# Hashed attention: an earlier score section, a later key layout, and the row normalisation on another engine

## What was changed

The hash, the key and value projection and the scoring of units move from four and three sections ahead of a sequence's queries to three and two; the stage has one section less. The bucket sums move from two sections ahead to one. The turning, copying and layout of bucket keys move from step 0 of the section after the sums to the end of the step that turns the sums (step 3), directly ahead of the section that uses them. On TensorE, the turning of the attention result and the weighing go ahead of the query and key scores; on VectorE the bucket copy goes ahead of the query maxima. The normalisation moves from VectorE to ScalarE, as scale times x plus an offset; GpSimd makes the offset with two small multiplications.

```diff
     UNITS, PROBS, VALUES, KEYS = 6, 3, 4, 3
-    sections = [(n, step) for n in range(-4, SEQS + 5) for step in range(4)]
+    sections = [(n, step) for n in range(-3, SEQS + 5) for step in range(4)]
     is_seq = lambda n: 0 <= n < SEQS
...
     turn_at = {(2 * g + 4, 3): g for g in range(groups)}
-    hash_at = lambda n, step: n + 4 if step == 2 and is_seq(n + 4) else None
-    kv_at = lambda n, step: group_at(n + 4) if step == (3 if n == -4 else 0) else None
-    FILL = 12
+    hash_at = lambda n, step: n + 3 if step == 2 and is_seq(n + 3) else None
+    kv_at = lambda n, step: group_at(n + 3) if step == (3 if n == -3 else 0) else None
+    FILL = 8
     unit_bank = lambda unit: 2 if unit < FILL and unit % 2 else U_BANK
     project_at = lambda n, step: group_at(n + 1) if step == 0 else None
-    unit_at = lambda n, step: 4 * (n + 3) + step if is_seq(n + 3) else None
+    unit_at = lambda n, step: 4 * (n + 2) + step if is_seq(n + 2) else None
     unit_last = lambda n, step: unit_at(n, step - 1) if step else unit_at(n - 1, 3)
...
             entries.append((("k",) + keys_at(n, step), range(4)))
-        if step == 0 and is_seq(n + 1):
-            misc.append(("keys", n + 1))
         if step == 3 and is_seq(n - 2):
...
             misc.append(("o", n - 2))
-        if step == 3 and is_seq(n + 2):
-            misc.append(("sums", n + 2))
+        if step == 3 and is_seq(n + 1):
+            misc.append(("sums", n + 1))
+            misc.append(("keys", n + 1))
         if kv_at(n, step) is not None:
...
 
+        norm_root_made = sem("norm_root_made")
+        minus_mean = sb("minus_mean", [P, TILES])
+        offset = sb("offset", [P, TILES])
         wqs = sb("wqs", [P, P])
...
                         pool.wait_ge(norm_done, g)
-                    pool.tensor_tensor(core.var_eps[:], core.meanvar[:, :, 1], core.eps[:], ALU.add).then_inc(norm_eps, 1)
+                    pool.tensor_tensor(core.var_eps[:], core.meanvar[:, :, 1], core.eps[:], ALU.add)
+                    pool.tensor_scalar(minus_mean[:], core.meanvar[:, :, 0], -1.0, None, ALU.mult).then_inc(norm_eps, 1)
                     pool.wait_ge(norm_eps, g + 1)
-                    pool.tensor_tensor(core.rstd[:], core.var_eps[:], core.minus_half[:], ALU.pow).then_inc(norm_rstd, 1)
+                    pool.tensor_tensor(core.rstd[:], core.var_eps[:], core.minus_half[:], ALU.pow).then_inc(norm_root_made, 1)
+                    pool.wait_ge(norm_root_made, g + 1)
+                    pool.tensor_tensor(offset[:], minus_mean[:], core.rstd[:], ALU.mult).then_inc(norm_rstd, 1)
 
...
                         weigh_corners(unit_last(n, step))
-                    if step == 0 and is_seq(n + 1):
+                    if step == 3 and is_seq(n + 1):
                         key_heads(n + 1)
...
                             pe.wait_ge(kv_out_v, g + 1)
-                        if seq >= 4:
-                            pe.wait_ge(o_out, seq - 3)
+                        if seq >= 3:
+                            pe.wait_ge(o_out, seq - 2)
                         if seq:
...
                     pe.wait_ge(bucket_out, n + 1)
-                    pe.wait_ge(sums_out, min(n + 4, SEQS))
+                    pe.wait_ge(sums_out, min(n + 3, SEQS))
                     if n:
...
                 for n, step in sections:
-                    if (n, step) == (-4, 3):
+                    if (n, step) == (-3, 3):
                         pe.matmul(bank[:, O_BANK, :], mneg[:, 0].rearrange("p j h -> p (j h)"), wkp[:], start=True, stop=True)
...
                         logits(unit)
+                    if step == 3 and is_seq(n - 2):
+                        turn_att(n - 2)
+                    if step == 0 and is_seq(n - 2):
+                        weigh(n - 2)
                     if query_at(n, step):
...
                         key_scores(*keys_at(n, step))
-                    if step == 0 and is_seq(n + 1):
-                        turn_keys(n + 1)
-                    if step == 3 and is_seq(n - 2):
-                        turn_att(n - 2)
-                    if step == 0 and is_seq(n - 2):
-                        weigh(n - 2)
+                    if step == 3 and is_seq(n + 1):
+                        turn_sums(n + 1)
                     if step == 0 and is_seq(n - 1):
...
                         turn_o(n - 2)
-                    if step in (1, 2) and is_seq(n + 2):
-                        sum_buckets(n + 2, step - 1)
-                    if step == 3 and is_seq(n + 2):
-                        turn_sums(n + 2)
+                    if step in (1, 2) and is_seq(n + 1):
+                        sum_buckets(n + 1, step - 1)
                     if kv_at(n, step) is not None:
...
                         turn(turn_at[n, step])
+                    if step == 3 and is_seq(n + 1):
+                        turn_keys(n + 1)
 
...
 
+                def norm(g):
+                    act.wait_ge(norm_stats, g + 1)
+                    act.wait_ge(norm_rstd, g + 1)
+                    for t in range(TILES):
+                        last = act.activation(core.x_tok[:, g * TILES + t, :], core.acc[:, t, :], ACT.Identity,
+                                              bias=offset[:, t:t + 1], scale=core.rstd[:, t:t + 1])
+                    last.then_inc(norm_done, 1)
+
                 def keys_copy(n):
...
                         weighed_out(n - 2)
-                    if step == 0 and is_seq(n + 1):
-                        keys_copy(n + 1)
                     if step == 3 and is_seq(n - 2):
...
                         shift_copy(n - 1)
-                    if step == 2 and is_seq(n + 2):
-                        sums_copy(n + 2)
+                    if step == 2 and is_seq(n + 1):
+                        sums_copy(n + 1)
                     if kv_at(n, step) is not None:
...
                         hash_tanh(hash_at(n, step))
+                    if (n, step - 1) in output_at:
+                        norm(output_at[n, step - 1])
                     if (n, step) in turn_at:
                         store(turn_at[n, step])
+                    if step == 3 and is_seq(n + 1):
+                        keys_copy(n + 1)
 
...
 
-                def norm(g):
-                    dve.wait_ge(norm_stats, g + 1)
-                    dve.wait_ge(norm_rstd, g + 1)
-                    for t in range(TILES):
-                        last = dve.tensor_scalar(core.x_tok[:, g * TILES + t, :], core.acc[:, t, :], core.meanvar[:, t, 0:1],
-                                                 core.rstd[:, t:t + 1], ALU.subtract, ALU.mult)
-                    last.then_inc(norm_done, 1)
-
                 for n, step in sections:
...
                         corner_max(unit_at(n, step))
+                    if step == 3 and is_seq(n + 1):
+                        buckets_out(n + 1)
                     if query_at(n, step):
...
                         attended(n - 2)
-                    if step == 3 and is_seq(n + 2):
-                        buckets_out(n + 2)
                     if kv_at(n, step) is not None:
...
                         residual(output_at[n, step])
-                    if (n, step - 1) in output_at:
-                        norm(output_at[n, step - 1])
 def ternary_ffn(core, name, w, out):
...
```

## The program it belongs to

```python
probsK = softmax(einsum(tanh(K @ planes_T) / scale, protos_T))   # 8 tables x 16 corners
bucket_K = jnp.einsum('bhts,bhtd->bhsd', probsK, K)
bucket_V = jnp.einsum('bhts,bhtd->bhsd', probsK, V)
scores = jnp.einsum('bhtd,bhsd->bhts', Q, bucket_K) / jnp.sqrt(jnp.float32(dim))
attn = jax.nn.softmax(scores, axis=-1)
out = jnp.einsum('bhts,bhsd->bhtd', attn, bucket_V)
x = _layernorm(x + out.transpose(0, 2, 1, 3).reshape(Bx, Tx, D) @ Wo.T + bo)
```

## Baseline

| | before |
| --- | --- |
| median of 3 runs | 2340.15 us (2336.44 to 2341.58) |
| profiled execution, its own time | 2342.27 us |
| span of that execution | 2340.5 us |
| TensorE busy | 2054.1 us (88%) |
| VectorE busy | 1419.3 us (61%) |
| ScalarE busy | 814.7 us (35%) |
| GpSimd busy | 732.8 us (31%) |

### One profiled run, no edit

How to read it: one execution, slowest core, us unless ns; L and a number is a source line. 1 busy time by engine, 2 the same in 40 slices (tenths; PEclk the granted TensorE clock), 3 DMA queues, 4 the chain that set the end, 5 groups by cost and what they waited for, 6 DMA issues and landing times. The chain is left out here.

```text
span 2340.5 us, 50041 instructions
## 1 busy us (share of the span) xinstructions
PE 2054.1 (88%) x20550; PEld 1634.5 (70%) x20550; DVE 1419.3 (61%) x3461; ACT 814.7 (35%) x1312; POOL 732.8 (31%) x939
## 2 busy tenths in 40 slices
PE   6888887899997999997999989796888877779998
PEld 4656565788885677776888877674666665458887
DVE  5555554555555455545777767647999999343443
ACT  1333333322221333343222222242354444255553
POOL 2445435111102122213767613222444444100000
PEclk8999999899998999997999998897799998779999
DMA  4000000000001000001111000000000000000000
GB/s 120 2 2 2 2 2 2 1 1 1 1 1 55 2 2 2 2 2 37 37 37 37 19 27 24 1 1 1 2 2 2 2 2 2 2 1 5 10 10 14
DMA packets 16993, 27.71 MB, mean 12 GB/s; under 512 B 3056, under 2 KB 12795, under 8 KB 15742
## 3 DMA queue, kind: packets, MB, share of 16 engines
q1 hardware_dynamic: 16766, 24.51, 3.2%
HBM read 22.41 MB, written 2.10 MB: 10 GB/s over the span
## 5 line engine op out<-in xcount | busy, mean ns | idle before, releaser
L1048 DVE TENSOR_REDUCE a_smax<-bank 128x2 f32<-128x320 f32 (+2 forms) x512 | 232.4, 517 | 195.3 <-PE bank L786 195.1
L427 DVE TENSOR_TENSOR m_hid<-m_silu,bank 128x512 f32<-128x512 f32 x256 | 175.7, 687 | 219.4 <-PE bank L251 159.9
L322 ACT ACTIVATE m_silu<-bank 128x512 f32<-128x512 f32 x256 | 152.9, 597 | 440.7 <-PE bank L251 440.6
L260 PEld LDWEIGHTS bank<-wide,m_hid 128*128 128x128 f32 x2048 | 265.9, 191 | 25.9 <-DVE m_hid L427 7.5
L260 PE MATMUL bank<-wide,m_hid 128*128 128x128 f32 x2048 | 272.0, 276 | 5.6 <-DVE m_hid L427 5.6
L945 ACT ACTIVATE a_prob<-bank 128x768 f32<-128x768 f32 (+1 forms) x256 | 179.8, 754 | 272.0 <-PE bank L821 272.0
L249 PE MATMUL bank<-m_x_hi,m_w_hi 128*128 128x512 f32 x512 | 225.7, 441 | 1.1 <-DVE m_w_lo L409 1.1
L251 PE MATMUL bank<-m_x_hi,m_w_lo 128*128 128x512 f32 x512 | 203.9, 398 | 0.0
L250 PE MATMUL bank<-m_x_lo,m_w_hi 128*128 128x512 f32 x512 | 202.1, 395 | 0.0
L1271 POOL TENSOR_TENSOR a_corner<-a_corner,a_csum 128x1024 f32<-128x1024 f32 x64 | 123.6, 1932 | 234.2 <-DVE a_csum L1680 234.2
L815 PE MATMUL bank<-a_qf,a_kz 32*128 32x160 f32 (+2 forms) x2048 | 128.4, 340 | 33.5 <-DVE a_smax L1048 26.5
(11 more groups left out here) (402 smaller groups left out, 4375.2 us busy)
## 6 DMA issues: line engine op xcount, KB each, us to landing
wide<-in_m_w SPq DMA_DIRECT2D x6, 1024.0 KB, 7.3
fold_wst<-in_f_up SPq DMA_DIRECT2D x9, 512.0 KB, 4.0
fold_wst<-in_f_down SPq DMA_DIRECT2D x9, 512.0 KB, 4.9
x_tok<-in_x SPq DMA_DIRECT2D x4, 512.0 KB, 6.0
wide<-in_f_h SPq DMA_DIRECT2D x2, 1024.0 KB, 7.4
out<-x_tok SPq DMA_DIRECT2D x8, 256.0 KB, 2.3
wide<-in_f_w SPq DMA_DIRECT2D x3, 256.0 KB, 3.2
w_l_wqkv<-in_l_wqkv SPq DMA_DIRECT2D x2, 192.0 KB
```

Of the source, the lines that this page charges most:

```text
L260: last = pe.matmul(bank[:, DOWN + nth % 2, t * P:(t + 1) * P], hid[:, k % 2, t * P:(t + 1) * P], w2[:, f, :], start=(f % FT == 0 and t == ...
L322: act.activation(silu[:, k % 2, :], bank[:, UP1 + k % 2, :], ACT.Silu).then_inc(silu_done, 1)
L427: dve.tensor_tensor(hid[:, k % 2, :], silu[:, k % 2, :], bank[:, UP3 + k % 2, :], ALU.mult).then_inc(hid_done, 1)
L1048: last = dve.tensor_reduce(smax[:, s, qt, h:h + 5:4], bank[:, b:b + 2, c:c + keys], AX_X, ALU.max)
```

## Forecast, written ahead of the run

VectorE was taken to set the pace in the stage's middle. Losses of 46 and 1 us less savings of 12, 16 and 9 were summed as +10 us, shaded to +5: 2345 us, range 2324 to 2360.

## Measured

The kernel now needs 1.6% more time.

The change makes the kernel slower: 2378.81 us, the median of 4 runs (2376.15 to 2383.05), against 2340.64 us (2336.44 to 2341.58, 4 runs). The ratio is 1.0164, with a 95% interval of 1.0149 to 1.0178. The time lies above the forecast range (2324 to 2360 us).

The account below looks back on a forecast made before the run.

Parts of the forecast that it names:

- the key chain: At each section's start, bucket copy to first query maximum takes 7.6 us; VectorE idles about 3.3 us, fourteen times: 46 us.
- the shorter ramp: One section with both kinds of work replaces a units-only and a queries-only section at the stage's ends: about 12 us saved.
- the normalisation: Leaves VectorE: 2.69 us a group, about six groups inside the crowded part, 16 us saved.
- the weighing ahead of the query scores: VectorE's wait for unit scores behind the weighing, 1.39 us in one section, mostly goes: about 9 us saved.
- the faster outcome: Key layout gets done while TensorE weighs, VectorE idles only about 1 us a section: about 2317 us; faster by over 0.2%: 0.33.
- the 47 forecast: Losses from the chain: 46 us of VectorE idling at section starts, and 1 us at the tail, where it meets TensorE.
- The shading: The summed +10 us for the kernel was lowered to +5, since part of the idle may absorb waits counted already.

## Review

### Why the prediction was wrong: one chain cost about what was forecast, and most of the savings inside the sections weren't there

The main cause of the slowdown is the key chain. The layout of a sequence's bucket keys, which had a whole section to spare, now stands directly ahead of the queries that need it, and behind another task of the same engine. With the queries' wait on it taken away and every instruction kept, the kernel took 2330.22 us instead of 2378.81 us (ratios to the kernel before 0.9941 and 1.0164), so the chain costs 2.2%, about 52 us of 2341 (49 by the medians). The rest of the change is then a gain of 0.6%, about 14 us, where 37 were forecast: 12 for the shorter ramp, 16 for the normalisation and 9 for the weighing ahead of the query scores.

**The chain: the mechanism was right, the size nearly, and in part by luck.** The forecast was that VectorE would idle 3.3 us at each section's start, 46 us over fourteen, since from the bucket copy the unit sums, GpSimd's weighing (1.93 us), its key layout (2.35 us) and the query scores (1.17 us) follow each other. VectorE's wait for the query scores was 46.1 us in thirteen sections, against 0.6 before; from the end of the copy to the first maximum it was 7.3 us in the section shown, against 7.6 forecast. The layout did not get done while TensorE weighed, as the faster outcome had it: TensorE was through at 1844.33 us, when the layout had just begun. But with the keys always ready, 10.5 us of that wait stayed, outside the first section, since TensorE's weighing stands ahead of the scores too. So part of the price lay elsewhere: in later unit logits (a wait of 15.3 us instead of 10.7) and in a lower clock, of which more below. That GpSimd's program order is a link of the chain was shown by exchanging its two tasks: 2345.35 us, which is 33 us back (37 by the ratios), with no instruction less. The Trainium skill says, under "Trainium Architecture — The Big Picture", "Inside one NeuronCore", that each engine has its own instruction stream and engines synchronise only through semaphores; the trace agrees, with the keys copied at 1842.99 us and their layout begun at 1844.26 us, when the stream's earlier task was through.

**The step that failed** is the pricing of what VectorE saves inside a section: 16 us for the normalisation and 9 us for the weighing's new place, both counted in full, as if VectorE still set the pace, after having said that it would wait for other engines; and no term for the new waits on TensorE that the shorter pipeline brings. In the profiled executions the stage is 34.1 us longer than before. The waits ahead of the first query maximum of each section account for 47.7 us, which is near the 47 forecast; the rest is a saving of 13.6 us. About 10 of these lie at the two ends of the stage, and 4 in the thirteen sections, where 25 were forecast.

**The normalisation: 16 us forecast, none measurable in this change.** The price of the work was about right in the old schedule: moved alone there it brought 0.76%, 18 us, though only five groups, not six, lie in the thirteen sections. But put back on VectorE in the changed kernel it cost nothing that the times can show (ratio 1.0152 against 1.0164 with it on ScalarE, intervals overlapping). In the thirteen sections the traces show VectorE with 11.9 us less to do and the sections 4.8 us shorter; the rest turned into waits for what TensorE makes. In the section looked at, of the 2.69 us of a group 1.23 turned into a wait for logits and 1.16 into a wait for the turned sums.

**The weighing ahead: 9 us forecast, and its worth depends on the chain.** The claim was that VectorE's wait for unit logits (1.39 us in one section) would go once TensorE weighed ahead of the query scores. By itself the move did bring the logits sooner: with the weighing put back behind the scores in the changed kernel, that wait was 20.8 us in thirteen sections instead of 15.3, and the kernel took 2400.73 us instead of 2378.81, since TensorE then has nothing to do while the keys are late. But from the kernel before to the changed one the same wait grew, from 10.5 to 15.3 us. And with the keys always ready, the weighing's 1.93 us held up the query scores themselves: put back behind them it made that kernel faster, 2330.22 to 2324.31 us.

**The shorter ramp: 12 us forecast, about 10 there, and a cost that was left out.** The beginning, to the first query maximum, became 11.8 us shorter although VectorE now stands 4.0 us ahead of that maximum, and the end 7.4 us longer, 1.5 of it in waits ahead of query maxima; without these waits that is 15.8 less 5.9. What the forecast lacked is the price inside the sections. With the keys always ready and the weighing behind the scores, VectorE waited 17.4 us for unit logits in thirteen sections; in the old schedule with the normalisation moved alone it waited 7.5 us. Those sections took 326.25 and 317.37 us, which takes back most of what the ramp gave. That both projections now stand in one section is a likely reason, and not shown.

**The clock: left out.** In thirteen sections TensorE's granted clock was 0.89 before and 0.85 after, and its busy time rose from 265.45 to 289.33 us, with 3803 and 3862 matmuls. The query scores took 1.17 us at the full clock. With TensorE's weighing put back behind them they came after an idle time of 4.25 us and took 2.09 us, at a granted clock of 0.50, which is the lower of its two levels, 1.2 and 2.4 GHz. With the layout ahead of the weighing on GpSimd the clock was 0.95 and TensorE busy for 262.42 us with as many matmuls as in the changed kernel. So the late layout slows TensorE, and in seven of thirteen sections the changed kernel's query scores, a link of the same chain, took 1.55 to 2.09 us. This fits with a gain of 33 us where 20 were expected from a chain shorter by 1.3 to 2 us a section; how much of it is the clock's was not measured apart. The Trainium skill describes such a swing between the levels in "TensorE: Matmul & The Clock Gate", "HAM oscillation — how this bites in real kernels", for a kernel that waits for DMA; the trace agrees in the direction, here with a wait for another engine.

**The shading.** The terms added up to +10 us, and +5 was predicted, on the ground that part of the idle time might absorb waits counted already. It was the savings that the waits absorbed. With the chain's terms as forecast and the savings at what they measured (14 us), the sum is 46 and 1 less 14, or 33 us, against the 38 measured.

### What to carry to other kernels

Once a change puts a chain through several engines ahead of the engine that sets the pace, price the savings again under that chain: what frees time on an engine that will wait can be worth nothing until the wait is gone. When a step loses its slack, look at what stands ahead of it in the program order of its own engine; exchanging two lines gave back 33 of 38 us here. Take separate parts of a change separately, and in more than one company: the normalisation's move (0.76% alone) did nothing measurable beside the late keys, and the weighing's new place saved about 20 us with the keys late and cost 6 with the keys in time.

### What the runs showed of the hardware

The clock's part was not expected. Sections with the same TensorE instructions (x3862) kept TensorE busy for 289.33 us at a granted clock of 0.85 and for 262.42 us at 0.95, when two tasks of GpSimd were exchanged. The clock was below full also where pauses were short: in the kernel before, TensorE never stood for more than 2.12 us at once between 1690 and 1960 us, and its granted clock was 0.90 and 0.93 in the two stretches of 50 us there.

ScalarE's four scaled and offset copies of 128x128 took 1.64 us together, against 2.69 us of the same group on VectorE. Of these 2.69 us, one of the four copies took 2.0 us, beside GpSimd's weighing of a unit; where GpSimd did next to nothing, all four took 1.10 us. Three rows of the kernel before:

```profile
1824.10 2.69 DVE L1732 TENSOR_SCALAR x_tok<-acc,meanvar,rstd 128x128 f32<-128x128 f32 x4
1824.26 1.93 POOL L1271 TENSOR_TENSOR a_corner<-a_corner,a_csum 128x1024 f32<-128x1024 f32 x1 [5.37 <-DVE a_csum L1680]
...
2023.49 1.10 DVE L1732 TENSOR_SCALAR x_tok<-acc,meanvar,rstd 128x128 f32<-128x128 f32 x4
```

All five groups in the thirteen sections of the kernel before took 2.69 us, each beside such a weighing. ScalarE's group took 1.64 us with GpSimd busy or idle. So some 1.6 us of a group's price on VectorE was a matter of what GpSimd did at that moment.
